# Graph attention kernel: the order of the three passes of the context product

## The edit

The matmuls of the context product in `context` take their passes from a list of their own, with the second and the third pass exchanged. The first and the second pass now have the same stationary weights, `pt_hi`. The moving operand was `hl_hi`, `hl_hi`, `hl_lo` and becomes `hl_hi`, `hl_lo`, `hl_hi`. The last matmul of a block is now lower by upper, and carries the stop flag. The number of instructions, the waits, the other products and the code of the last slot stay as they were.

```diff
 PASSES = (("hi", "hi"), ("lo", "hi"), ("hi", "lo"))
+WEIGHT_PASSES = (("hi", "hi"), ("hi", "lo"), ("lo", "hi"))
...
                     for j in range(NS):
                         if i == 0:
                             pe.wait_ge(p_lo_ready, s.done(NS, j + 1))
-                        for a, b in PASSES:
+                        for a, b in WEIGHT_PASSES:
                             wide = HL if b == "hi" else H
                             last = nc.tensor.matmul(ctx_ps[:, i, 0:wide], pt[a][:, j, i * P:(i + 1) * P],
                                                     hl[b][:, j, 0:wide],
-                                                    start=(j == 0 and a == b), stop=(j == NS - 1 and b == "lo"))
+                                                    start=(j == 0 and a == b), stop=(j == NS - 1 and a == "lo"))
```

## What the kernel has to compute

```python
for l in range(2):
    m_left, m_right = h @ W_left[l].T, h @ W_right[l].T
    u_left, u_right = h @ m_left.T / temper, h @ m_right.T / temper
    u = u_left * triu(adj, 1) + u_left * diag_mask + u_right * triu(adj, 1).T
    e = exp(u) * adj
    attention = e / (e.sum(2) + 1e-10)
    h_lin = h @ W_lin[l].T + b_lin[l]
    ctx = attention @ h_lin
    h = relu(layer_norm(ctx, ln_a[l], ln_b[l]))
out = layernorm(x + h)
```

## Baseline

| | |
|---|---|
| time, median of 3 runs | 944.9 us (944.66 to 945.46) |
| profiled execution | 943.91 us, its span 942.2 us |
| mean granted TensorE clock | 0.997 |
| TensorE matmul busy | 929.5 us (99%), 7738 matmuls |
| TensorE weight load busy | 928.4 us (99%), 7738 loads |
| VectorE busy | 773.8 us (82%) |
| ScalarE busy | 555.6 us (59%) |
| GpSimd busy | 406.9 us (43%) |

### Its profile

One profiled execution on the slowest core, in us unless ns is written; L12 is line 12 of the kernel. 1 busy time (PEld: TensorE's weight loads), 2 busy tenths in 40 slices (PEclk: granted clock), 3 DMA queues, 4 the chain that ended last, 5 costly groups with the idle time before them and its releaser, 6 DMA issues.

```text
span 942.2 us, 21285 instructions
## 1 busy us (share of the span) xinstructions
PE 929.5 (99%) x7738; PEld 928.4 (99%) x7738; DVE 773.8 (82%) x1750; ACT 555.6 (59%) x1217; POOL 406.9 (43%) x422
## 2 busy tenths in 40 slices
PE   9999999999999999999999999999999999999995
PEld 9999999999999999999999999999999999999995
DVE  6887998778987889878897789877898778987787
ACT  4665656655656656566556555565665665565565
POOL 2322564335642356324563236532465325553252
PEclk9999999999999999999999999999999999999998
DMA  8853244333452343514345252533416343262201
GB/s 174 202 118 75 57 107 108 84 74 80 84 141 52 74 90 75 152 43 83 77 90 141 52 86 62 133 98 67 97 35 151 80 83 81 48 150 85 51 2 67
DMA packets 306008, 85.01 MB, mean 90 GB/s; under 512 B 268272, under 2 KB 305904, under 8 KB 305904
## 3 DMA queue, kind: packets, MB, share of 16 engines
q1 hardware_dynamic: 305360, 83.27, 39.2%
q10 hardware_dynamic: 544, 0.39, 0.1%
HBM read 58.46 MB, written 25.17 MB: 89 GB/s over the span
## 4 chain that ended last, share of the span: by engine, by line
PE 98%; DVE 1%; issue 0%; POOL 0%; ACT 0%; POOLq 0%; DVEq 0%
PE both L459 28%; PE both L473 14%; PE ctx_ps L514 14%; PE proj L459 14%; PE both L494 14%; PE both L488 14%; PE spare L543 0%; PE ctx_ps L521 0%; PE spare L423 0%; PE spare L551 0%; DVE masked L825 0%; POOL out_inv L1037 0%; DVE stats L854 0%; PE both L547 0%; DVE zy L865 0%
## 5 line engine op out<-in xcount | busy, mean ns | idle before, releaser
L1033 POOL TENSOR_TENSOR std<-moments,half 128x2 f32<-128x2 f32 x64 | 82.8, 1294 | 231.6 <-DVE moments L859 231.6
L1042 POOL TENSOR_TENSOR hl_lo<-hl_full,hl_hi 128x384 fp32r<-128x384 f32 x126 | 130.8, 1050 | 92.5 <-ACT hl_hi L621 92.5
L626 ACT ACTIVATE expd<-masked 128x256 f32<-128x256 f32 x128 | 53.6, 419 | 95.9 <-DVE masked L829 95.9
L473 PE MATMUL both<-wt_g_hi,ht_hi 128*128 128x256 f32 (+1 forms) x384 | 106.6, 278 | 0.0
L459 PE MATMUL both<-ht_hi,wr_hi 128*128 128x256 f32 (+1 forms) x384 | 106.3, 278 | 0.3 <-issue 0.3
L473 PE MATMUL both<-wt_g_hi,ht_lo 128*128 128x256 f32 x384 | 106.4, 277 | 0.0
L473 PE MATMUL both<-wt_g_lo,ht_hi 128*128 128x256 f32 x384 | 106.2, 277 | 0.0
L494 PE MATMUL both<-wt_g_lo,ht_hi 128*128 128x256 f32 x384 | 106.2, 277 | 0.0
L488 PE MATMUL both<-wt_g_hi,ht_hi 128*128 128x256 f32 x384 | 106.1, 276 | 0.0
L488 PE MATMUL both<-wt_g_hi,ht_lo 128*128 128x256 f32 x384 | 106.1, 276 | 0.0
L488 PE MATMUL both<-wt_g_lo,ht_hi 128*128 128x256 f32 x384 | 106.1, 276 | 0.0
(11 more groups left out here) (130 smaller groups left out, 3375.8 us busy)
## 6 DMA issues: line engine op xcount, KB each, us to landing
z_rows<-zy SPq DMA_DIRECT2D x32, 384.0 KB, 2.6
tiles<-z_rows SPq DMA_DIRECT2D x128, 96.0 KB, 3.1
tiles<-in_x SPq DMA_DIRECT2D x124, 96.0 KB, 3.3
x_res<-in_x SPq DMA_DIRECT2D x31, 384.0 KB, 4.1
out<-zy SPq DMA_DIRECT2D x31, 384.0 KB, 3.2
adj_tiles<-in_adj SPq DMA_DIRECT2D x128, 64.0 KB, 2.7
adj_stage<-in_adj SPq DMA_DIRECT2D x32, 256.0 KB, 3.7
w_stage<-in_L_gnn_W_lin SPq DMA_DIRECT2D x2, 576.0 KB, 5.9
```

What stands on the lines that cost most here:

```text
L473: nc.tensor.matmul(proj[i][:, 0:wide], ht[a][:, s.half, k, i * P:(i + 1) * P], wt[b][:, s.layer, k, 0:wide], start=(k == 0 and a == b), st ...
L626: nc.scalar.activation(expd[:, j, :], masked[:, j, j * P:j * P + S], ACT.Exp, scale=1.0 / TEMPER).then_inc(exp_ready, 1)
L1033: nc.gpsimd.tensor_tensor(std[:, :], moments[:, :, 1], half[:, :], ALU.pow).then_inc(std_ready, 1)
L1042: nc.gpsimd.tensor_tensor(hl["lo"][:, i, 0:H], hl_full[:, i, :], hl["hi"][:, i, 0:H].bitcast(F32), ALU.subtract).then_inc(hl_lo_ready, 1)
```

## Forecast, written ahead of the run

The prediction took TensorE to bound the kernel; 756 context matmuls times about zero change, with no wait moved, gave 945.1 us, no change, with a range of 943.4 to 947.4 us.

## Measured

New time over old: 1.0135, so slower.

The kernel with the change takes 957.37 us (956.80 to 958.06), the kernel before 944.81 us on the same chip: a ratio of 1.0135, with a 95% interval of 1.0123 to 1.0148. The prediction was 945.1 us, with a range of 943.4 to 947.4 us.

What follows compares the result with a forecast made beforehand.

Steps and rivals of the forecast that it cites:

- TensorE bounds this kernel: Whole kernel: the chain that ended last is TensorE for 98% of the span; each nanosecond per context matmul is worth 0.76 us.
- shared weights bring no gain: Context product: loads are hidden behind the matmul before in either order, so a second matmul with the same weights saves nothing.
- the sum: Context products of 63 slots: 756 matmuls times about zero change each, so no change from the order.
- The slower side: Context matmuls: the new order costs 3 ns on each of 756, adding 2.3 us, to 947.2 us; slower by over 0.2%: 0.27.
- The 176 ns: Last slot, where pairs share weights: nine starts from 929.34 to 930.75 us lie 176 ns apart, against 173.3 ns mid-run.

## Looking back

### Why the prediction was wrong

- The main cause (a slot is one graph in one layer, and ends with the 54 matmuls of its linear part and scores behind a context product): the exchange put a matmul of 386 columns where one of 384 had been at the end of each context product, and the pattern 386, 384, 386 ahead of the next stage left TensorE at a slower pace for all of the 54 matmuls of the linear part and the scores that follow, 6.36 us a slot in place of 6.14 us. Over the run these stages took 406.6 in place of 394.2 us, 12.4 of the 12.9 us by which the span grew. With the new order kept and only the last matmul of each context product narrowed from 386 to 384 columns, the kernel took 945.44 us, against 957.37 us with the change and 944.51 us for the kernel before beside it. With all twelve matmuls at 386 columns, the old order took 946.20 us and the new order 945.95 us, so at equal widths the order of the tiles costs nothing. The sequence 386, 384, 386 itself was run with the new order alone.
- That TensorE bounds this kernel, so that what a matmul costs more goes straight to the end, held. TensorE's busy time grew by 12.2 us, the span by 12.9 us.
- That shared weights bring no gain, since each matmul has its own load behind the matmul before, held. After the change there are still 7738 loads for 7738 matmuls, and a context product takes 2.09 us in place of 2.08 us. The Trainium skill, in "TensorE: Matmul & The Clock Gate", section "Step-by-step: what each phase is for", says that the engine pulls a weight load ahead of the matmuls in flight. The trace agrees: the load for the matmul that starts at 408.49 us starts at 408.32 us, when the matmul before it does. That load lasts 0.19 us in the trace, past the start of its own matmul, so the trace doesn't show how far it is hidden; that sharing the weights changes nothing is what the times show.
- The step that failed is the sum: "the change removes no matmul and no column", so the sum was "756 times about zero". It priced the twelve matmuls that the diff touches, and took the other 108 of the slot for fixed. In fact nearly all of the price, 12.4 of 12.9 us, was on 54 matmuls that the diff doesn't name. "No column" was true of the total and false of the place: the two extra columns moved from the second to the third pass.
- The slower side was named as 3 ns on each of the 756 context matmuls, 947.2 us. Its mechanism was wrong as well as its size: the context products grew by 0.1 us in all. The 176 ns that it took from the last slot was no test of shared weights: that slot has another order of widths too (386 and 384 in turn, then 386 twice), and in its last passes it changes the PSUM bank at every matmul, not every two.
- The trace before had hints. In three early slots 45 matmuls of the linear part and the scores, behind a short transposition of weights, already ran at 118 ns each (30.68 to 35.87 us), against 113.7 ns in the others, with the clock at 1.00. After the context product the first three spacings of the linear part averaged 117 ns (403.99 to 404.34 us), and the others 113.5 ns. And the code widens the first matmul of that stage to 258 columns, two more than are needed. Together they suggest that TensorE has a second pace and that it depends on how one stage is handed to the next.
- Of the pace itself the Trainium skill says, in "TensorE: Matmul & The Clock Gate", section "Back-to-back issue gap", that in a stream of loads and matmuls the spacing is set by both. For a matmul by itself it gives N / 2.4 + 2.5 ns, by which an estimate for 256 columns is 109.2 ns. No run here shows 109.2 ns as a steady pace of these matmuls. The two paces of these runs, as means over a stage of 54, are 113.5 and 117.8 ns at the same granted clock of 1.00.

### What to carry to other kernels

When TensorE is the bound and runs without a gap, a change of the order of matmuls is also a change of the sequence of their widths: compare the spacing of starts in every stage of the trace, not only in the one that was edited, and look in the trace before for stretches of the same matmuls at two paces. Where the widths in a group differ by a few columns, try the variants (a column or two more or less at the end of a stage or at the head of the next), since here two columns in one matmul of a slot of 120 were worth 12 us. To learn whether an order of operands matters at all, make the widths equal first.

### What the runs showed of the hardware that was not expected

- Matmuls of 256 columns that follow each other without a gap ran at one of two steady paces, 113.5 ns (6.13 us for 54) or 117.8 ns (6.36 us for 54), with the same code and the granted clock at 1.00. After the change the slow pace stood in 60 slots alike, and the kernel before has it in three stretches of 45 matmuls.
- Behind a context product, the sequence of widths ahead chooses between them, and not the last width alone. A product whose last three matmuls were 386, 386, 384 columns wide gave 6.14 us for the 54 matmuls behind it; 386, 384, 384 gave 6.15; 386, 386, 386 gave 6.17, after seven slow spacings, where the groups ahead were 386, 386, 384, and 6.15 where all were 386 wide; 386, 384, 386 gave 6.36.
- It is not the only thing that chooses. Behind three matmuls of 128 columns, 45 matmuls took 5.38 us in the kernel before and 5.23 us after the change.
- The slow pace can reach further than one stage. With 386, 384, 386 in all four groups of the context product the projections behind the slow linear part ran at 6.13 us; with it in the last group alone they ran at 6.37 us, and the kernel took 974.17 us.
- What in TensorE keeps the pace was not tried, and stays open. The timelines above print starts in steps of 10 ns, too coarse to see anything between a load and its matmul. Other widths for the first matmul of the linear part were not run either.
